# Second normalisation of a fused mixer and mixture-of-experts kernel: where the odd heads' mean and variance are computed

## The chip, the core and the metric

The kernel runs on one core of a Trainium2 chip. The metric is the device time of one execution in microseconds (us). A core has five engines with a queue each: TensorE (PE; its weight loads are shown apart as PEld), VectorE (DVE), ScalarE (ACT), GpSimd (POOL) and SyncE (SP), which here only issues transfers. They run at their own pace and meet at semaphores. A queue is worked off in order: an instruction that waits holds everything behind it on its engine.

## The reference

The input x has 16 batches of 128 rows of 256 numbers. The rows of a batch belong to 16 heads of 8 rows. Two stages follow each other, each added to its input:

```python
x = x + xattn(layernorm(x), k, fside, ctx, ctx)
x = x + ffn(layernorm(x), w_gate, w1, w3, w2)

# xattn, per batch and head, rows i and j of the head, l along 256
kv[i, j] = v[i] * ctx[j]
y[i, j]  = causal_conv(kv[i, j], k[head]) + kv[i, j] * fside[row]
out[j]   = sum over i of y[i, j] * ctx[i]

# layernorm along 256: (x - mean(x)) / sqrt(var(x) + 1e-5)

# ffn, 8 experts, the best 2 of each row
p = softmax(30 * tanh(x @ w_gate / 30))
out = sum over the best 2 experts e of p[e] * (silu(x @ w1[e]) * (x @ w3[e])) @ w2[e]
```

The change concerns the second layernorm, between the two stages.

## The kernel before

One head of all 16 batches, 128 rows of 256, is one tile. The **mixing loop** (t = 0 to 15, written out on every engine, not a loop on the chip) computes one head per step, in a pipeline over the engines:

- ScalarE normalises head t+3 (first layernorm, `normalise`, its moments from `stats` of head t+4 or so: a copy with an accumulated sum, a mean, a square with an accumulated sum, a variance).
- PE transposes the head (`vc_ps`), ScalarE copies it out (`take_vc`), GpSimd forms the products kv of head t+1 in two halves (`products`) and a product u for the skip term (`skip_in`).
- PE convolves each half by matmuls with a Toeplitz matrix (`conv`, two halves m = 0 and 1 with 4 and 8 matmul instructions, into `conv_ps`).
- VectorE multiplies the result by ctx (`z`, `scale_by_c`), sums over i (`mixT`, `sum_i`); PE transposes that back (`mix_rows`); one step later VectorE adds the base to it (`xn`, `add_base`). So step t finishes xn of head t-1.

On xn the second layernorm works, in **pairs** of heads, pair p being heads 2p and 2p+1. On VectorE each head gets `bn_stats` (`moments`, L784) right behind xn and `bn_aggr` (`moments_end`, L797) behind the next base, which leaves mean and variance in `mv2`. ScalarE copies both heads' variance plus epsilon to `ve2` and the negated means to `nm2` (`var2`, L564 and L565, at even t behind `soften`); GpSimd raises ve2 to the power -1/2 (`rstd2_of`, L465, first thing of odd t); ScalarE makes the normalised rows (`make_rows`, L572 and L578) and a copy (`copy_rows`). The rows are routed: PE transposes them and takes the logits, ScalarE does tanh and exp (`soften`), VectorE picks the best two experts (`choose`, even t) and the rows' places among the experts (`place`, odd t, ending with the cast to `dest`, L836), and GpSimd scatters each head's rows twice to a table in HBM (`send`, L472, two indirect transfers a head, behind u of a step). In steps 9 to 12 VectorE also computes the table of the first expert tiles (`table_...`, single-partition instructions such as `past`, L855).

The **order around the change** is written by hand in the loops. On VectorE a step is z and mixT of half 0, xn of the head before, its bn_stats, the multiply into mix_ps and base, bn_aggr, then choose (even t) or place (odd t), then z and mixT of half 1. In the last step's wake the queue goes on with place of pair 5, xn of head 15, its moments, and choose of pair 6. On ScalarE the last pair's variance stands behind tanh and exp of pair 6; on GpSimd the last rstd2 stands ahead of the last 12 scatters (heads 10 to 15).

The **expert stage** takes 39 tiles of 128 rows; tiles 0 to 3 early, on PE between the last mixing work. Tile 4 and the later ones are loaded by SP (`load_tile`, xin) once all scatters have landed; from there PE works tile after tile.

Of the kernel before, what the change touches and what calls it, by code (L numbers as in the profile page):

```python
# [5 lines left out]
P = 128  # L6
# [6 lines left out]
ACT = mybir.ActivationFunctionType  # L13
AX = mybir.AxisListType

LN_EPS = 1e-5
# [4 lines left out]
def xattn_ffn_kernel(nc, x, fside, ctx, k, w_gate, w1, w3, w2, out):  # L21
# [9 lines left out]
    B, D, L = x.shape  # L31
    H = k.shape[0]
# [30 lines left out]
    with ExitStack() as es:  # L63
        def sb(name, shape, dt=F32, scope=es):
            return scope.enter_context(nc.sbuf_tensor(name, shape, dt))

        def sem(name):
            return es.enter_context(nc.semaphore(name))
# [34 lines left out]
        junk = sb("junk", [P, L])  # L103
# [6 lines left out]
        ve2 = sb("ve2", [P, 2])  # L110
        nm2 = sb("nm2", [P, 2])
        rstd2 = sb("rstd2", [P, 2])
        nmr2 = sb("nmr2", [P, 2, 1])
        xT2 = sb("xT2", [P, 2, LB, P])

# [105 lines left out]
        s_kv, s_conv, s_z, s_mixT = sem("s_kv"), sem("s_conv"), sem("s_z"), sem("s_mixT")  # L221
        s_mixps, s_skip, s_base = sem("s_mixps"), sem("s_skip"), sem("s_base")
        s_xn, s_st2, s_mv2 = sem("s_xn"), sem("s_st2"), sem("s_mv2")
        s_ve2, s_nm2, s_rstd2, s_nmr2 = sem("s_ve2"), sem("s_nm2"), sem("s_rstd2"), sem("s_nmr2")
        s_xst = sems("s_xst", 4)
        s_rowA, s_rowB = sem("s_rowA"), sem("s_rowB")
# [26 lines left out]
        def after(eng, s, n):  # L253

            if not (isinstance(n, int) and n <= 0):
                eng.wait_ge(s, n)

        def wait_apart(eng, *waits):

            for s, n in waits:  # L260
                eng.wait_ge(s, n)
            eng.sem_inc(s_apart[eng.engine], 1)
# [150 lines left out]
        def _(pool):  # L413
# [45 lines left out]
                pool.tensor_tensor(u[:, h % 2, :], xhat[:, h % XH, :], cr[:, h % RING, :], ALU.mult).then_inc(s_u, 1)  # L459

            def rstd2_of(p):
                pool.wait_ge(s_ve2, p + 1)
                after(pool, s_nmr2, 2 * p)
                after(pool, s_rowA, 2 * p)
                pool.tensor_tensor(rstd2[:, :], ve2[:, :], neg_half[:, :], ALU.pow).then_inc(s_rstd2, 1)  # L465
# [55 lines left out]
        def _(act):  # L521
# [36 lines left out]

            def var2(p):

                a = 2 * p % 4
                act.wait_ge(s_mv2, 2 * p + 2)
                after(act, s_rstd2, p)
                act.activation(ve2[:, :], mv2[:, a:a + 2, 1], ACT.Copy, bias=LN_EPS).then_inc(s_ve2, 1)  # L564
                act.activation(nm2[:, :], mv2[:, a:a + 2, 0], ACT.Copy, scale=-1.0).then_inc(s_nm2, 1)  # L565

            def make_rows(p):

                act.wait_ge(s_nm2, p + 1)
                act.wait_ge(s_rstd2, p + 1)  # L570
                for a in range(2):
                    act.activation(nmr2[:, a, :], nm2[:, a:a + 1], ACT.Copy, scale=rstd2[:, a:a + 1]).then_inc(s_nmr2, 1)  # L572
                for a in range(2):
                    h = 2 * p + a
                    act.wait_ge(s_nmr2, h + 1)
                    act.wait_ge(s_xn, h + 1)
                    scattered(act, h - SLOTS)
                    act.activation(rows[:, h % SLOTS, 0, 0:L], xn[:, h % 4, :], ACT.Identity, bias=nmr2[:, a, :],  # L578
                                   scale=rstd2[:, a:a + 1]).then_inc(s_rowA, 1)
# [158 lines left out]
        def _(dve):  # L738
# [41 lines left out]

            def moments(h):
                dve.wait_ge(s_xn, h + 1)
                after(dve, s_ve2, h // 2 - 1)
                dve.bn_stats(st2[:, h % 2, :], xn[:, h % 4, :]).then_inc(s_st2, 1)  # L784

            def make_base(h):
# [6 lines left out]
                dve.tensor_tensor(base[:, h % 2, :], mix_ps[:, SKIP], xr[:, h % RING, :], ALU.add).then_inc(s_base, 1)  # L793

            def moments_end(h):
                wait_apart(dve, (s_st2, h + 1))
                dve.bn_aggr(mv2[:, h % 4, :], st2[:, h % 2, :]).then_inc(s_mv2, 1)  # L797

            def choose(p):
# [123 lines left out]
            for t in range(H):  # L923
                scale_by_c(t, 0)
                sum_i(t, 0)
                if t >= 1:
                    add_base(t - 1)
                    moments(t - 1)
                make_base(t)
                if t >= 1:  # L930
                    moments_end(t - 1)
                if t % 2 == 0 and is_pair((t - 4) // 2):
                    choose((t - 4) // 2)
                if t == 2 * EARLY_PAIR + 6:
                    table_full(early_link)
                if t == 2 * EARLY_PAIR + 7:
                    table_past(early_link)
                if t == 2 * EARLY_PAIR + 8:
                    table_early(early_link)
                    assert done_early[0] == TABLE_A_STEPS  # L940
                if t % 2 == 1 and t < H - 1 and is_pair((t - 5) // 2):
                    place((t - 5) // 2)
                    if t == 2 * EARLY_PAIR + 5:
                        dve.wait_ge(s_next, EARLY_PAIR + 1)
                        dve.tensor_tensor(cnt_a[:, :], after_pair(EARLY_PAIR)[0:1, :], region[0:1, :],
                                          ALU.subtract).then_inc(s_setup, 1)
                        dve.wait_ge(s_setup, 12)
                scale_by_c(t, 1)
                sum_i(t, 1)
# [28 lines left out]

            place(PAIRS - 3)
            add_base(H - 1)  # L980
            moments(H - 1)
            moments_end(H - 1)
            meta(0, 0)
            meta(1, 1)
            choose(PAIRS - 2)
# [335 lines left out]
```

## Time and profile before

| | |
|---|---|
| median of 3 runs | 361.44 us (359.94 to 361.93) |
| profiled execution | 362.37 us, span of its trace 360.6 us |
| PE busy | 327.6 us, 91% of the span |
| VectorE busy | 217.0 us, 60% |
| GpSimd busy | 177.1 us, 49% |
| ScalarE busy | 143.5 us, 40% |

The span is the time from the first to the last instruction in the trace; some 1.8 us lie around it. The busy shares are means over two unlike stages. In the stretch from 82.89 to 98.35 us, a pair of steps of the mixing loop, VectorE is busy for 14.87 us of 15.46, PE for 15.23, GpSimd for 13.70 and ScalarE for 9.52. From 176 to 340 us, in the expert stage, PE is busy for all 164 us, VectorE for 68.51, GpSimd for 49.11, ScalarE for 48.23.

In the rows below a timeline line gives the start in us, the duration in us, the engine, the line of the kernel, the operation, out<-in with their shapes, the count, and in brackets how long the engine was idle before and what ended that. Instructions of one engine overlap a little at their ends, and the end of a matmul is modelled. Names in rows have their trailing digits left out: `ve`, `nm` and `st` can be the first or the second layernorm's, which the line tells apart.

### The profile page before, as it was taken

To read this page: it belongs to the slowest core of one execution; us is meant where nothing else is said; L and a number is where in the kernel's file an instruction comes from. 1 tells how busy PE (TensorE), PEld (TensorE's weight loads), DVE (VectorE), ACT (ScalarE), POOL (GpSimd) and SP (SyncE) were. 2 spreads that over 40 slices of the span, in tenths; PEclk is the share of its full clock that TensorE was granted. 3 is DMA by queue.
4 is the path that set the end of the run, shared out by engine and by line. 5 is a ranking of instruction groups with operands and counts; after the bars stand their busy time and mean duration, and the time that the engine had idled before them with its cause. 6 is when DMAs were issued, how large, how long until landed. Compare 5 with 4: busy or idle time off the path is not lost.

```text
span 360.6 us, 6359 instructions
## 1 busy us (share of the span) xinstructions
PE 327.6 (91%) x1463; PEld 231.7 (64%) x1464; DVE 217.0 (60%) x522; ACT 143.5 (40%) x383; POOL 177.1 (49%) x157
## 2 busy tenths in 40 slices
PE   1799899989998899997899999999999999999980
PEld 1444355445544454465788888888888888888860
DVE  3679889998999998574787423432343244323420
ACT  2532867555661425647553222222222222222220
POOL 5447786999879872754223322332233223322331
PEclk9999999989999999999999999999999999999996
DMA  4789976876764212463233233313331323223000
GB/s 132 216 237 356 336 206 195 292 231 174 231 212 135 74 60 58 149 170 70 42 58 56 36 59 58 51 32 58 54 53 36 58 49 44 44 50 58 2 2 0
DMA packets 37896, 39.99 MB, mean 111 GB/s; under 512 B 5360, under 2 KB 32752, under 8 KB 37872
## 3 DMA queue, kind: packets, MB, share of 16 engines
q1 hardware_dynamic: 30288, 30.88, 28.3%
q0 software_dynamic: 7152, 8.43, 13.9%
q10 hardware_dynamic: 432, 0.40, 0.4%
q8 instruction: 10, 0.16, 0.2%
q14 instruction: 14, 0.11, 0.1%
HBM read 26.14 MB, written 16.56 MB: 118 GB/s over the span
## 4 chain that ended last, share of the span: by engine, by line
PE 56%; DVE 16%; issue 10%; SPq 8%; DMA 5%; POOL 1%; ACT 1%; POOLq 1%; DVEq 0%; ACTq 0%
PE conv_ps L1183 27%; PE rank_ps L1230 8%; PE gate_ps L1230 8%; DVE z L763 7%; PE mix_ps L1219 4%; PE conv_ps L1062 3%; DMA xr<-in_x_dram 2%; PE vc_ps L1110 2%; DVE mixT L769 2%; POOL regions L472 1%; SPq L325 1%; PE conv_ps L1161 1%; DVE mix_ps L791 1%; DVE xn L779 1%; SPq L321 1%
## 5 line engine op out<-in xcount | busy, mean ns | idle before, releaser
L507 POOL DMA_INDIRECT out_dram<-ys,idx x39 | 61.9, 1586 | 135.2 <-ACT ys L684 118.8
L1062 PE MATMUL conv_ps<-kv,toep 128*128 128x512 f32 x192 | 91.2, 618 | 1.0 <-ACT bias_pp L619 0.8
L977 DVE COPY gT<-mix_ps 128x512 f32<-128x512 f32 x35 | 24.2, 692 | 92.3 <-PE mix_ps L1219 92.3
L1183 PE MATMUL conv_ps<-W13h,xTh 128*128 (+1 forms) x140 | 63.7, 455 | 1.4 <-DVE xTl L962 1.4
L1062 PEld LDWEIGHTS conv_ps<-kv,toep 128*128 128x128 f32 x192 | 35.9, 197 | 37.9 <-issue 36.7
L449 POOL TENSOR_TENSOR kv<-vcT 128x1024 f32<-128x1024 f32 x30 | 58.1, 1951 | 2.0 <-PE conv_ps L1062 1.8
L1183 PE MATMUL conv_ps<-W13h,xTl 128*128 (+1 forms) x140 | 55.2, 394 | 0.0
L1183 PE MATMUL conv_ps<-W13l,xTh 128*128 (+1 forms) x140 | 55.1, 393 | 0.0
L763 DVE TENSOR_TENSOR z<-conv_ps,vcT 128x1024 f32<-128x1024 f32 x32 | 38.9, 1217 | 6.3 <-PE conv_ps L1062 6.2
L769 DVE TENSOR_REDUCE mixT<-z 128x128 f32<-128x1024 f32 x32 | 39.0, 1220 | 1.1
L472 POOL DMA_INDIRECT regions<-rows,dest x32 | 31.9, 996 | 14.4 <-issue 8.7
L1230 PE MATMUL gate_ps<-W,gT 128*128 (+1 forms) x144 | 34.1, 379 | 0.9 <-DVE gT L977 0.9
L971 DVE TENSOR_TENSOR gated<-act,conv_ps 128x512 f32<-128x512 f32 x38 | 26.0, 687 | 10.7 <-issue 6.9
L1230 PE MATMUL rank_ps<-W,gT 128*128 (+1 forms) x136 | 32.1, 378 | 0.0
L1183 PEld LDWEIGHTS conv_ps<-W13h,xTh 128*128 128x128 f32 x140 | 26.4, 189 | 6.8 <-issue 2.4
L1230 PEld LDWEIGHTS gate_ps<-W,gT 128*128 128x128 f32 x144 | 27.1, 189 | 5.4 <-issue 1.1
L1183 PEld LDWEIGHTS conv_ps<-W13h,xTl 128*128 128x128 f32 x140 | 26.3, 188 | 5.9
L1183 PEld LDWEIGHTS conv_ps<-W13l,xTh 128*128 128x128 f32 x140 | 26.5, 189 | 3.8
L1230 PEld LDWEIGHTS rank_ps<-W,gT 128*128 128x128 f32 x136 | 25.7, 189 | 4.1
L684 ACT ACTIVATE ys<-gate_ps,wt 128x256 f32<-128x256 f32 x18 | 8.6, 476 | 48.6 <-PE gate_ps L1230 48.6
L664 ACT ACTIVATE xTh<-vc_ps 128x256 fp32r<-128x256 f32 x35 | 13.4, 383 | 33.1 <-PE vc_ps L1110 33.0
L684 ACT ACTIVATE ys<-rank_ps,wt 128x256 f32<-128x256 f32 x17 | 8.1, 476 | 44.5 <-PE rank_ps L1230 44.5
(172 smaller groups left out, 450.6 us busy)
## 6 DMA issues: line engine op xcount, KB each, us to landing
W<-in_L_ffn_w_dram SPq DMA_DIRECT2D x24, 512.0 KB, 6.0
xin<-regions SPq DMA_DIRECT2D x39, 129.0 KB, 2.5
xr<-in_x_dram SPq DMA_DIRECT2D x16, 128.0 KB, 3.4
cr<-in_ctx_dram SPq DMA_DIRECT2D x16, 128.0 KB, 3.8
kpad<-in_L_xattn_k_dram SPq DMA_DIRECT2D x16, 128.0 KB, 3.3
toep<-kpad SPq DMA_DIRECT2D x16, 128.0 KB, 3.0
out_dram<-xn SPq DMA_DIRECT2D x16, 128.0 KB, 3.4
regions<-filler SPq DMA_DIRECT2D x12, 129.0 KB, 3.1
```

Source lines behind the costliest of these rows:

```text
L449: pool.tensor_tensor(kv[:, h % 2, m], v.unsqueeze(2).to_broadcast([P, B, NH, NH]), c.unsqueeze(3).to_broadcast([P, B, NH, NH]), ALU.mult). ...
L472: pool.indirect_dma_start(out=regions, out_offset=bass.IndirectOffsetOnAxis(ap=dest[:, h % SLOTS, c:c + 1], axis=0), in_=rows[:, h % SLOTS ...
L507: pool.indirect_dma_start(out=out_rows, out_offset=bass.IndirectOffsetOnAxis(ap=idx[q4][:, :], axis=0), in_=ys[q][:, :], in_offset=None, b ...
L684: act.activation(ys[q][:, :], y[:, 0:L], ACT.Copy, scale=wt[:, q4, :]).then_inc(s_ys, 1)
L763: dve.tensor_tensor(z[:, m], conv_ps[m][:, :].rearrange("p (b j i) -> p b j i", b=B, j=NH), cb.unsqueeze(2).to_broadcast([P, B, NH, NH]), ...
L769: dve.tensor_reduce(mixT[:, h % 2, m, :], z[:, m].rearrange("p b j i -> p (b j) i"), AX.X, ALU.add).then_inc(s_mixT, 1)
L971: dve.tensor_tensor(gated[:, r, :], act1[:, r, :], h3, ALU.mult).then_inc(s_gated, 1)
L977: dve.tensor_copy(gT[:, q].rearrange("p m t -> p (m t)"), g).then_inc(s_gT, 1)
L1062: mm = pe.matmul(conv_ps[m][:, c * 512:(c + 1) * 512], toep[:, h % 3, (m - n) * P:(m - n + 1) * P], kv[:, h % 2, n].rearrange("p b j i -> ...
L1183: mm = pe.matmul(bank, x_part[:, r, m, :], w_part, start=(m == 0 and w_part is high and x_part is xTh), stop=(m == LB - 1 and x_part is xTl))
L1219: mm = pe.transpose(g[:, m * P:(m + 1) * P], gated[:, q, m * P:(m + 1) * P], ident[:, :])
L1230: mm = pe.matmul(y[:, 0:L], gT[:, q, m, :], W2[:, bass.ds(e, 1), m, :], start=(m == 0), stop=(m == KB - 1))
```

## The change

For each pair the even head's moments stay with bn_stats and bn_aggr on VectorE. The odd head's are computed by ScalarE, in `var2`: a copy of xn with accumulated sum, the negated mean from it, a square of xn minus the mean with accumulated sum, the variance plus epsilon from it. var2's two copies from mv2 stay, for one column instead of two, and come first. The new instructions wait for xn of the odd head rather than for its mv2. On VectorE the odd heads' bn_stats and bn_aggr leave the even steps, and those of head 15 leave the queue behind the last step. `rstd2_of` waits for two signals of ve2 a pair, the second from the odd head's variance.

```diff
             def rstd2_of(p):
-                pool.wait_ge(s_ve2, p + 1)
+                pool.wait_ge(s_ve2, 2 * p + 2)
...
             def var2(p):
 
-                a = 2 * p % 4
-                act.wait_ge(s_mv2, 2 * p + 2)
+                h = 2 * p + 1
+                act.wait_ge(s_mv2, p + 1)
                 after(act, s_rstd2, p)
-                act.activation(ve2[:, :], mv2[:, a:a + 2, 1], ACT.Copy, bias=LN_EPS).then_inc(s_ve2, 1)
-                act.activation(nm2[:, :], mv2[:, a:a + 2, 0], ACT.Copy, scale=-1.0).then_inc(s_nm2, 1)
+                act.activation(ve2[:, 0:1], mv2[:, 2 * p % 4, 1:2], ACT.Copy, bias=LN_EPS).then_inc(s_ve2, 1)
+                act.activation(nm2[:, 0:1], mv2[:, 2 * p % 4, 0:1], ACT.Copy, scale=-1.0).then_inc(s_nm2, 1)
+                act.wait_ge(s_xn, h + 1)
+                act.activation(junk[:, :], xn[:, h % 4, :], ACT.Copy, accum_out=sum2[:, :]).then_inc(s_sum2, 1)
+                act.wait_ge(s_sum2, p + 1)
+                act.activation(nm2[:, 1:2], sum2[:, :], ACT.Copy, scale=-1.0 / L).then_inc(s_nm2, 1)
+                act.wait_ge(s_nm2, 2 * p + 2)
+                act.activation(junk[:, :], xn[:, h % 4, :], ACT.Square, bias=nm2[:, 1:2],
+                               accum_out=ssq2[:, :]).then_inc(s_ssq2, 1)
+                act.wait_ge(s_ssq2, p + 1)
+                act.activation(ve2[:, 1:2], ssq2[:, :], ACT.Copy, bias=LN_EPS, scale=1.0 / L).then_inc(s_ve2, 1)
...
                     add_base(t - 1)
-                    moments(t - 1)
+                    if t % 2 == 1:
+                        moments(t - 1)
                 make_base(t)
-                if t >= 1:
+                if t % 2 == 1:
                     moments_end(t - 1)
...
             place(PAIRS - 3)
             add_base(H - 1)
-            moments(H - 1)
-            moments_end(H - 1)
             meta(0, 0)
```

On VectorE, step 6 of the mixing loop, from xn of head 5 to choose, before (xn the second stage's input, esum and best the first of choose):

```order
L779 TENSOR_TENSOR xn<-mix_ps,base 128x256 [waits s_rowA,s_xst1,s_base,s_mixps]
L784 BN_STATS st2<-xn 128x6 [waits s_ve2,s_xn]
L791 TENSOR_TENSOR mix_ps<-mix_ps,cr 128x256 [waits s_mixps,s_skps,s_x0]
L793 TENSOR_TENSOR base<-mix_ps,xr 128x256 [waits s_skip]
L797 BN_AGGR mv2<-st2 128x2 [waits s_st2]
L803 TENSOR_REDUCE esum<-ex 128x2 [waits s_wt,s_ex]
```

and the same stretch of VectorE's queue after the change:

```order
L791 TENSOR_TENSOR xn<-mix_ps,base 128x256 [waits s_rowA,s_xst1,s_base,s_mixps]
L803 TENSOR_TENSOR mix_ps<-mix_ps,cr 128x256 [waits s_mixps,s_skps,s_x0]
L805 TENSOR_TENSOR base<-mix_ps,xr 128x256 [waits s_skip]
L815 TENSOR_REDUCE esum<-ex 128x2 [waits s_wt,s_ex]
L818 MAX best<-ex 128x8 [waits s_ex]
```

The two moments instructions are gone, and the multiply into mix_ps stands right behind xn. In odd steps nothing moves.

On ScalarE, behind the mixing loop, from tanh of pair 6 to the rows of the last pair, before (th and ex are pair 6's, the names with a 2 the last pair's):

```order
L597 ACTIVATE th<-gate_ps 128x16 [waits s_best_at,s_logit]
L600 ACTIVATE ex<-th 128x16 [waits s_th]
L564 ACTIVATE ve2<-mv2 128x2 [waits s_rstd2,s_mv2]
L565 ACTIVATE nm2<-mv2 128x2
L572 ACTIVATE nmr2<-nm2,rstd2 128x1 [waits s_rstd2,s_nm2]
```

and the same place on ScalarE after the change:

```order
L609 ACTIVATE th<-gate_ps 128x16 [waits s_best_at,s_logit]
L612 ACTIVATE ex<-th 128x16 [waits s_th]
L567 ACTIVATE ve2<-mv2 128x1 [waits s_rstd2,s_mv2]
L568 ACTIVATE nm2<-mv2 128x1
L570 ACTIVATE junk,sum2<-xn 128x256 [waits s_xn]
L572 ACTIVATE nm2<-sum2 128x1 [waits s_sum2]
L574 ACTIVATE junk,ssq2<-xn,nm2 128x256 [waits s_nm2]
L577 ACTIVATE ve2<-ssq2 128x1 [waits s_ssq2]
L584 ACTIVATE nmr2<-nm2,rstd2 128x1 [waits s_rstd2,s_nm2]
```

Four instructions, each waiting for the one before it, stand between the small copies and nmr2; the last of them gives the signal that GpSimd's rstd2 waits for. Inside the loop the same four stand behind the small copies of every pair.

## Rows read from the trace of the kernel before

**Rows 1.** Page, chain that ended last: shares by engine.

```profile
PE 56%; DVE 16%; issue 10%; SPq 8%; DMA 5%; POOL 1%; ACT 1%; POOLq 1%; DVEq 0%; ACTq 0%
```

**Rows 2.** Timeline of VectorE, step 6 of the mixing loop.

```profile
62.87 0.41 DVE L779 TENSOR_TENSOR xn<-mix_ps,base 128x256 f32<-128x256 f32 x1
63.31 0.43 DVE L784 BATCH_NORM_STATS2 st<-xn 128x6 f32<-128x256 f32 x1
63.66 0.42 DVE L791 TENSOR_TENSOR mix_ps<-mix_ps,cr 128x256 f32<-128x256 f32 x1
...
64.45 0.17 DVE L797 BATCH_NORM_AGGREGATE mv<-st 128x2 f32<-128x6 f32 x1
64.54 0.14 DVE L803 TENSOR_REDUCE esum<-ex 128x2 f32<-128x16 f32 x1
...
65.47 1.22 DVE L763 TENSOR_TENSOR z<-conv_ps,vcT 128x1024 f32<-128x1024 f32 x1
```

**Rows 3.** Timelines of PE and VectorE: conv, and z behind it.

```profile
47.20 5.40 PE L1062 MATMUL conv_ps<-kv,toep 128*128 128x512 f32 x12
50.91 1.22 DVE L763 TENSOR_TENSOR z<-conv_ps,vcT 128x1024 f32<-128x1024 f32 x1 [0.32 <-PE conv_ps L1062]
61.70 5.40 PE L1062 MATMUL conv_ps<-kv,toep 128*128 128x512 f32 x12
...
82.89 1.23 DVE L763 TENSOR_TENSOR z<-conv_ps,vcT 128x1024 f32<-128x1024 f32 x1 [1.56 <-PE conv_ps L1062]
```

**Rows 4.** Timelines of GpSimd and VectorE, steps 7, 11 and 13.

```profile
71.98 1.94 POOL L449 TENSOR_TENSOR kv<-vcT 128x1024 f32<-128x1024 f32 x1
72.57 1.38 DVE L836 CAST dest<-destf 128x4 int32<-128x4 f32 x1
...
103.62 1.94 POOL L449 TENSOR_TENSOR kv<-vcT 128x1024 f32<-128x1024 f32 x1
104.80 0.80 DVE L855 TENSOR_TENSOR past<-tile_f,upto 1x32 f32<-1x32 f32 x1
...
122.08 0.72 POOL L459 TENSOR_TENSOR u<-xhat,cr 128x256 f32<-128x256 f32 x1
122.66 0.17 DVE L836 CAST dest<-destf 128x4 int32<-128x4 f32 x1
```

**Rows 5.** Timeline of ScalarE, moments of the first layernorm (head 15).

```profile
97.03 0.40 ACT L527 ACTIVATE junk<-xr 128x256 f32<-128x256 f32 x1
...
97.55 0.20 ACT L529 ACTIVATE nm<-sum 128x1 f32<-128x1 f32 x1
97.79 0.51 ACT L531 ACTIVATE junk<-xr,nm 128x256 f32<-128x256 f32 x1
...
98.42 0.20 ACT L534 ACTIVATE ve<-ssq 128x1 f32<-128x1 f32 x1
```

**Rows 6.** Timelines of VectorE, ScalarE, GpSimd and PE, last pair and handover.

```profile
139.79 0.42 DVE L779 TENSOR_TENSOR xn<-mix_ps,base 128x256 f32<-128x256 f32 x1
141.04 0.20 ACT L564 ACTIVATE ve<-mv 128x2 f32<-128x2 f32 x1 [0.24 <-DVE mv L797]
141.32 0.69 POOL L465 TENSOR_TENSOR rstd<-ve,neg_half 128x2 f32<-128x2 f32 x1 [7.57 <-ACT ve L564]
142.19 1.04 POOL L472 DMA_INDIRECT regions<-rows,dest  x1 [0.18 <-issue]
...
156.40 0.96 POOL L472 DMA_INDIRECT regions<-rows,dest  x1 [0.30 <-issue]
...
164.67 0.44 PE L1110 MATMUL vc_ps<-ident,xin 128*128 128x128 f32 x2 [1.27 <-DMA xin<-regions]
```

**Rows 7.** Timelines of GpSimd, ScalarE and PE, steps 3 and 4.

```profile
38.73 1.95 POOL L449 TENSOR_TENSOR kv<-vcT 128x1024 f32<-128x1024 f32 x1
39.59 0.42 ACT L527 ACTIVATE junk<-xr 128x256 f32<-128x256 f32 x1 [1.49 <-DMA xr<-in_x_dram]
43.58 1.88 PE L1062 MATMUL conv_ps<-kv,toep 128*128 128x512 f32 x4
```

More of the change, by code:

```diff
@@ L112, in xattn_ffn_kernel @@
         rstd2 = sb("rstd2", [P, 2])
+        sum2 = sb("sum2", [P, 1])
+        ssq2 = sb("ssq2", [P, 1])
         nmr2 = sb("nmr2", [P, 2, 1])
@@ L223, in xattn_ffn_kernel @@
         s_xn, s_st2, s_mv2 = sem("s_xn"), sem("s_st2"), sem("s_mv2")
+        s_sum2, s_ssq2 = sem("s_sum2"), sem("s_ssq2")
         s_ve2, s_nm2, s_rstd2, s_nmr2 = sem("s_ve2"), sem("s_nm2"), sem("s_rstd2"), sem("s_nmr2")
@@ L559, in var2 @@
             def var2(p):
-                a = 2 * p % 4
-                act.wait_ge(s_mv2, 2 * p + 2)
+                h = 2 * p + 1
+                act.wait_ge(s_mv2, p + 1)
                 after(act, s_rstd2, p)
-                act.activation(ve2[:, :], mv2[:, a:a + 2, 1], ACT.Copy, bias=LN_EPS).then_inc(s_ve2, 1)
-                act.activation(nm2[:, :], mv2[:, a:a + 2, 0], ACT.Copy, scale=-1.0).then_inc(s_nm2, 1)
+                act.activation(ve2[:, 0:1], mv2[:, 2 * p % 4, 1:2], ACT.Copy, bias=LN_EPS).then_inc(s_ve2, 1)
[9 more added lines that the diff above has]
+                act.activation(ve2[:, 1:2], ssq2[:, :], ACT.Copy, bias=LN_EPS, scale=1.0 / L).then_inc(s_ve2, 1)
             def make_rows(p):
-                act.wait_ge(s_nm2, p + 1)
+                act.wait_ge(s_nm2, 2 * p + 2)
                 act.wait_ge(s_rstd2, p + 1)
@@ L782, in moments @@
                 dve.wait_ge(s_xn, h + 1)
-                after(dve, s_ve2, h // 2 - 1)
+                after(dve, s_ve2, h - 2)
                 dve.bn_stats(st2[:, h % 2, :], xn[:, h % 4, :]).then_inc(s_st2, 1)
@@ L795, in moments_end @@
             def moments_end(h):
-                wait_apart(dve, (s_st2, h + 1))
+                wait_apart(dve, (s_st2, h // 2 + 1))
                 dve.bn_aggr(mv2[:, h % 4, :], st2[:, h % 2, :]).then_inc(s_mv2, 1)
```

## The prediction

> **What bounds the kernel now.** I read the chain of work that ended last first, then each engine's timeline over the mixing loop, then over the handover to the experts. The chain is mostly PE, with VectorE second and 10% issue [rows 1]. In order of time it has three parts that matter. From z at 50.91 [rows 3] to the end of the mixing loop it runs down VectorE's queue (z, mixT, xn, moments, base, choose or place, again). In the handover GpSimd's scatters set the pace [rows 6]. Behind it PE works alone through the expert tiles; the change touches nothing there, so only the moment at which that part starts can move. So the sum has two terms: how much earlier the mixing loop ends, and how much later the last pair's variance reaches GpSimd.
>
> I number steps as the loops do: step t finishes xn of head t-1. Odd steps keep their moments on VectorE and run place; even steps lose them and run choose.
>
> **What VectorE gets back in an even step.** In step 6 xn starts at 62.87, bn_stats at 63.31, the multiply into mix_ps at 63.66 [rows 2]. Without bn_stats the multiply needs no result of xn and can follow at the spacing it has now behind bn_stats, 63.66 - 63.31 = 0.35: saved (63.66 - 62.87) - 0.35 = 0.44 us. bn_aggr holds esum back by 64.54 - 64.45 = 0.09. Together 0.53 us a step, less than the busy time of the two instructions, since they overlap their neighbours. Seven such steps and the tail would be over 4 us if all of it reached the path.
>
> **What of it reaches the path.** After choose VectorE needs conv of the same head. In step 4 VectorE was already waiting for it: z started at 50.91, 50.91 - 47.20 = 3.71 us after that conv group started [rows 3]. In step 6 the group starts at 61.70, so z cannot start before 65.41; it did at 65.47 [rows 2, 3]. The 0.53 is therefore cut to 0.06 by PE in step 6. Step 14 has the same instructions on both engines, and I take the same. Step 2 gives nothing, as the chain does not yet run through VectorE, step 4 nothing, because z waited 0.32 for PE and would wait longer, and step 8 nothing, because z waited 1.56 us for PE [rows 3]. Steps 10 and 12 are left, longer by the expert tables' arithmetic, where the whole 0.53 can be gained at first.
>
> Next comes a lock between VectorE and GpSimd. The cast to dest in step 7 took 1.38 us and ended within 0.03 us of GpSimd's kv product (71.98 + 1.94 = 73.92); in step 13 the same cast took 0.17 and began shortly before GpSimd's u ended at 122.80 [rows 4]. In step 11 the table's past took 0.80 for 32 elements and ended 0.04 after the kv product that started at 103.62 [rows 4]. So these small VectorE instructions wait for the GpSimd instruction in hand, and GpSimd's time, not VectorE's, then sets when step 7, 11 and 13 go on. If VectorE arrives 0.53 earlier at past, it still waits for 105.56: the gain of step 10 is gone. If it arrives 0.53 earlier at dest of step 13, at 122.13, it meets u, which started at 122.08, and waits for 122.80: the gain of step 12 is gone. The 0.06 of step 6 goes the same way in step 7. GpSimd itself is not released earlier, since its scatters wait for those casts. The Trainium skill says why ("SBUF — State Buffer", section Who interferes with whom): a cast, or a VectorE instruction with two SBUF inputs beside a reading GpSimd one, needs the port pair the two engines share, and whichever came second blocks for the whole instruction. By that rule, the trace agreeing, no head start shorter than the GpSimd instruction helps. Without it, were the ends above chance, steps 10 and 12 would keep 1.06 us.
>
> Bounds for the loop: nothing below (0), and above five steps at 0.53 = 2.65. I take 0.1, the end to which rows 3 and 4 point.
>
> **What ScalarE takes on.** A pair adds four instructions and two accumulator reads. Their like for the first normalisation stand in the trace, at dependent spacing: copy at 97.03, mean at 97.55, square at 97.79, variance at 98.42 plus 0.20 [rows 5]: 98.62 - 97.03 = 1.59 us. The two small copies of before stay, on one column instead of two. Inside the loop this is nearly hidden: today ScalarE waits there for mv, which comes 64.45 + 0.17 - 62.87 = 1.75 us after xn's start [rows 2]. After the change it starts when xn ends, 0.41 after its start, and is ready 0.41 + 1.59 = 2.00 after it; today's copy to ve2, 0.20 long [rows 6], ends about 0.25 after mv, at 2.00 as well. So instructions queued behind it (stats, take_vc) and GpSimd's rstd2 see no difference.
>
> In step 2 nothing waits for xn, so the added work is late by its whole length. ScalarE idles 1.49 us right behind it, until x of head 7 lands at 39.59 [rows 7], so about 0.1 is left over there. GpSimd gets rstd2 1.6 us later and its kv product, queued behind, ends at 38.73 + 1.95 + 1.6 = 42.28; conv of head 4 starts at 43.58 [rows 7]. So this costs nothing, and becomes a cost if x lands sooner (a rival below).
>
> **The tail, where it is not hidden.** For the last pair the order on ScalarE is tanh and exp of pair 6, then the variance. Today ve2 starts at 141.04 after an idle 0.24, and rstd2 at 141.32 [rows 6]. xn of head 15 ended at 139.79 + 0.42 = 140.21, so after the change ScalarE is the late one: it is free at 141.04 - 0.24 = 140.80, runs the two small copies in about 0.2, then 1.59. That ends between 142.5 and 142.6, against 141.04 + 0.20 = 141.24 now: 1.3 us later. Behind rstd2 GpSimd queues the last 12 scatters, from 142.19 to 156.40, at one interval throughout ((156.40 - 142.19)/11 = 1.29), and behind those come xin of tile 4 and PE, which already waits 1.27 us for it at 164.67 [rows 6]. Nothing in that line has slack, so the 1.3 goes through whole. VectorE's lost bn_stats and bn_aggr free about 0.6 us there for choose, which waits for exp and then for PE, and so gain nothing. Bounds: 0, if something else held the scatters, and 1.59 plus the two copies, 1.8.
>
> **Sum.** 1.3 - 0.1 = +1.2 us. On the profiled execution (362.37 us, span 360.6) that is 363.6; that execution lies 0.9 above the median of the runs, 361.44, so I predict 361.44 + 1.2 = 362.6, within half a per cent (1.8 us), which is about what a measurement of this kernel can tell from no change. This case's own range is 361.7 to 363.4.
>
> **Rivals.**
> - *VectorE's time is carried through.* If conv comes as early as z does and the locks fall elsewhere, steps 6 to 14 give 2.65, and the tail takes 1.3: 361.44 - 1.35 = 360.1. For it: the chain's long stay on VectorE. Against it: 65.41 beside 65.47, and the casts' ends [rows 3, 4]. The Trainium skill leans this way ("Perfetto Trace Analysis", section Optimizing Scalar/DVE Operations): if VectorE is saturated, moving work to ScalarE may make sense. The busy share bears out the condition; that sentence would make the sum this rival's.
> - *A lock is missed.* If step 7's cast falls into a gap of GpSimd, its 1.38 - 0.17 = 1.21 goes and perhaps the 1.56 of step 8 behind it. With the tail: 361.44 + 1.2 - 2.77 = 359.9, down to 358.5 with the first rival's steps. Against it: kv started 0.59 before the cast, and VectorE gains 0.06.
> - *Slower: the cover of step 2 is gone.* ScalarE's 1.49 idle is a wait for a load. If x of head 7 lands earlier, stats of that head, GpSimd's rstd of heads 6 and 7 and the first rows of pair 0 all stand behind the added 1.59, and rows of pair 0 are what PE waits for before conv of head 4. It decides as soon as the load comes over 0.1 us sooner than in this profile; then up to 1.5 is added: 361.44 + 1.2 + 1.5 = 364.1. For it: the chain ran through these very instructions at 40 us. Against it: an earlier load also moves all of it forward.
> - *The change does not do what it says.* The moments of the odd heads stay off VectorE in the built order, so this has no chance worth a number.
>
> **How the numbers follow.** Forecast 0.55, carried through 0.20, missed lock 0.08, slower by step 2 0.17. Faster than 359.6: a quarter of the second and most of the third, 0.11. Slower than 363.25: a fifth of the first and most of the fourth, 0.25. The rest, 0.64, is no change. The range of 359.8 to 364.3 takes in more than half of the carried-through case and of the slow one; some 0.2 is left outside.
>
> **What would show it.** In the changed profile VectorE has 8 bn_stats of xn. z behind choose in steps 6 and 14 waits for conv by some 0.4 us. past of step 11 and dest of steps 7 and 13 end with a GpSimd instruction, the casts longer than 0.17. In the tail rstd2 starts 2.3 to 2.5 us after xn of head 15 ends (now 1.11), and the 12 scatters follow without a new gap. The forecast is wrong if the scatters start no later, measured from xn, or if the loop's end moves by over 1 us.

## The result, and the profile after

The changed kernel takes 362.06 us (median of 20 runs, 360.73 to 364.22), the kernel before 360.91 (20 runs beside them, 359.39 to 362.44). The ratio is 1.0035 with a 95% interval of 1.0018 to 1.0052: a third of a per cent slower, +1.15 us by the medians. Predicted was +1.2 us.

The two profiled executions by themselves say the opposite: the one after took 361.37 us (span 359.6), the one before 362.37 (360.6), since the former lies 0.7 below its kernel's median and the latter 1.5 above. So I compare stretches, and leave the totals to the medians.

The page of the profile after, busy time of each engine, and the shares of the chain that ended last by engine:

```profile
PE 327.7 (91%) x1463; PEld 231.6 (64%) x1464; DVE 214.2 (60%) x506; ACT 154.3 (43%) x431; POOL 176.7 (49%) x157
PE 65%; SPq 8%; issue 8%; DVE 8%; ACT 4%; DMA 3%; POOL 3%; POOLq 1%; DVEq 0%; ACTq 0%
```

VectorE is down to 506 instructions, ScalarE up to 431, and in the chain VectorE's 16% of before [rows 1] have become 8%, while PE has 65%. By the instruction counts (before 522 and 383) the load has moved as the change says: 16 fewer on VectorE, 48 more on ScalarE. The chain is one path through each trace, and in the handover it takes another one after than before (below).

Steps 6 and 7 of the mixing loop after the change, VectorE's and GpSimd's timelines (start, length, engine, line, operation, what it waited for), answering to [rows 2, 4]:

```profile
64.44 1.22 DVE L775 TENSOR_TENSOR z<-conv_ps,vcT 128x1024 f32<-128x1024 f32 x1 [0.38 <-PE conv_ps L1073]
70.98 1.94 POOL L452 TENSOR_TENSOR kv<-vcT 128x1024 f32<-128x1024 f32 x1
71.41 0.15 DVE L844 COPY next_at<-rank_ps 128x8 f32<-128x8 f32 x1
71.53 1.43 DVE L848 CAST dest<-destf 128x4 int32<-128x4 f32 x1
72.87 1.21 DVE L775 TENSOR_TENSOR z<-conv_ps,vcT 128x1024 f32<-128x1024 f32 x1
```

In step 6 z now waits 0.38 us for PE's conv: VectorE came earlier and was not let on. In step 7 the cast to dest takes 1.43 us and ends at 72.96, within 0.04 of the kv product (70.98 + 1.94 = 72.92).

The last pair and the handover after the change, timelines of VectorE, ScalarE, GpSimd and PE, answering to [rows 6]:

```profile
138.17 0.42 DVE L791 TENSOR_TENSOR xn<-mix_ps,base 128x256 f32<-128x256 f32 x1
138.96 0.22 ACT L612 ACTIVATE ex<-th 128x16 f32<-128x16 f32 x1
139.09 0.19 ACT L567 ACTIVATE ve<-mv 128x1 f32<-128x1 f32 x1
139.27 0.40 ACT L570 ACTIVATE junk<-xn 128x256 f32<-128x256 f32 x1
140.03 0.51 ACT L574 ACTIVATE junk<-xn,nm 128x256 f32<-128x256 f32 x1
140.66 0.20 ACT L577 ACTIVATE ve<-ssq 128x1 f32<-128x1 f32 x1
140.94 0.69 POOL L468 TENSOR_TENSOR rstd<-ve,neg_half 128x2 f32<-128x2 f32 x1 [8.76 <-ACT ve L577]
141.81 1.04 POOL L475 DMA_INDIRECT regions<-rows,dest  x1 [0.18 <-issue]
...
155.82 0.96 POOL L475 DMA_INDIRECT regions<-rows,dest  x1 [0.30 <-issue]
143.25 0.66 PE L1091 MATMUL gate_ps<-ident,rows 128*128 128x128 f32 x4 [0.76 <-ACT rows L590]
163.09 0.44 PE L1121 MATMUL vc_ps<-ident,xin 128*128 128x128 f32 x2 [0.60 <-DMA xin<-regions]
165.86 0.47 PE L1194 MATMUL conv_ps<-W13h,xTh 128*128 128x512 f32 x1 [0.60 <-DVE xTl L975]
```

ScalarE needs 139.27 to 140.86 for the last head, 1.59 us as worked out, and rstd2 starts 140.94 - 138.17 = 2.77 us after that head's xn starts; before it was 141.32 - 139.79 = 1.53. The 12 scatters follow at one spacing, as before. Two things are new: PE waits 0.76 us for the rows of the last pair, which it did not before, and its wait for xin of tile 4 is shorter (0.60 against 1.27), with another of 0.60 behind it, for xTl.

### The profile page after: what moved, and what is told of

Its sections match the earlier page's. It is cut to its first block, busy times and chain, and to the rows that moved or that the text cites. A ratio compares the mean times of both kernels' runs of the same rounds, so it can differ in the third digit from the quotient of the medians.

```text
span 359.6 us, 6377 instructions
## 1 busy us (share of the span) xinstructions
PE 327.7 (91%) x1463; PEld 231.6 (64%) x1464; DVE 214.2 (60%) x506; ACT 154.3 (43%) x431; POOL 176.7 (49%) x157
## 3 DMA queue, kind: packets, MB, share of 16 engines
q0 software_dynamic: 7152, 8.43, 13.6%
## 4 chain that ended last, share of the span: by engine, by line
PE 65%; SPq 8%; issue 8%; DVE 8%; ACT 4%; DMA 3%; POOL 3%; POOLq 1%; DVEq 0%; ACTq 0%
PE conv_ps L1194 27%; PE conv_ps L1073 9%; PE rank_ps L1241 8%; PE gate_ps L1241 8%; PE mix_ps L1230 4%; DVE z L775 3%; PE vc_ps L1121 2%; DMA xr<-in_x_dram 2%; SPq L328 1%; DVE mixT L781 1%; SPq L324 1%; SPq L330 1%; PE gate_ps L1099 1%; SPq L323 1%; ACT W13h L299 1%
## 5 line engine op out<-in xcount | busy, mean ns | idle before, releaser
L475 POOL DMA_INDIRECT regions<-rows,dest x32 | 31.7, 989 | 13.8 <-issue 6.6
L1241 PEld LDWEIGHTS gate_ps<-W,gT 128*128 128x128 f32 x144 | 27.1, 189 | 5.4 <-issue 1.1
```

The costliest lines, as they stand in the source:

```text
L475: pool.indirect_dma_start(out=regions, out_offset=bass.IndirectOffsetOnAxis(ap=dest[:, h % SLOTS, c:c + 1], axis=0), in_=rows[:, h % SLOTS ...
L1241: mm = pe.matmul(y[:, 0:L], gT[:, q, m, :], W2[:, bass.ds(e, 1), m, :], start=(m == 0), stop=(m == KB - 1))
```

## The experiments

Each ratio is against runs of the kernel before on the same chip, 12 runs against 29 to 35 (the last one 6 against 11). The ratio and its 95% interval, in brackets, come from the single runs and are not the quotient of the two medians; where the two differ, the interval decides. In the code, ... marks lines left out.

**Only the last pair changed.** An `on_act(p)` decides for each pair whether ScalarE takes its odd head:

```
+        def on_act(p):
+            return p == PAIRS - 1
```

> The kernel before, with the odd head's moments on ScalarE in the last pair alone (pairs 0 to 6 both heads on VectorE as before). Theory A (the prediction's sum: the loop gives about 0.1 us, the tail costs 1.2 us): the whole loss is here, +1.2 us, 362.1, ratio 1.0033. Theory B (the loop gives 1.0 to 2.6 us and the tail costs 2.2 to 3.8): +2.2 to +3.8 us, ratio 1.006 to 1.010. Theory C (ScalarE's added work in the loop costs the 1.15 us, and the later rows of the last pair cost nothing, because the handover has another bound): 0.0 us, ratio 1.000.

362.04 us against 361.02 (+1.02), ratio 1.0015 (0.9992 to 1.0039). Theory B is excluded; the interval does not part A (1.0033) from C (1.000), and the ratio lies midway, while the difference of the medians is nearer A's. The trace has rstd2 at 140.46, 2.77 us after the last xn, as with the whole change.

**All pairs changed but the last.**

```
+            return p < PAIRS - 1
```

> The changed kernel, with both heads of the last pair on VectorE as before (pairs 0 to 6 as changed). Theory A: the loop's own gain, -0.1 us with bounds 0 and -0.6, ratio 0.998 to 1.000. Theory B: -1.0 to -2.6 us, ratio 0.993 to 0.997. Theory C: +1.2 us, ratio 1.003.

360.91 against 361.02 (-0.11), ratio 1.0006 (0.9977 to 1.0036): near A's figure, B excluded, C's 1.003 still inside the interval. Timelines of VectorE and GpSimd, the last xn and the last rstd2:

```profile
137.88 0.42 DVE L810 TENSOR_TENSOR xn<-mix_ps,base 128x256 f32<-128x256 f32 x1
139.45 0.69 POOL L480 TENSOR_TENSOR rstd<-ve,neg_half 128x2 f32<-128x2 f32 x1 [7.59 <-ACT ve L581]
```

The distance is back at 1.57 us, and by the medians so is the time. Seven of the eight pairs bring nothing that can be measured. That they do no harm either, against theory C, is borne out by the last run below: it has ScalarE's added work in every pair and a ratio of 0.9927, against 0.9965 for two of its edits without that work.

**VectorE loaded as before.**

```
                     if t % 2 == 1:
                         moments(t - 1)
+                    else:
+                        dve.wait_ge(s_xn, t)
+                        dve.bn_stats(spare[:, t // 2, :], xn[:, (t - 1) % 4, :])
```

> The changed kernel, and in each even step from 2 to 14 VectorE also computes bn_stats of the odd head into a tile that nobody reads, 0.44 us with its issue: VectorE is loaded nearly as before while ScalarE keeps its added work and the tail stays as changed. Theory A (VectorE's saving in the loop reaches the end by 0.1 us only): 0 to +0.3 us against the changed kernel, so +1.2 to +1.5 us against the kernel before, ratio 1.003 to 1.004. Theory B (the saving is carried through, and a dearer tail ate it): +1.0 to +2.6 against the changed kernel, +2.2 to +3.8 against the one before, ratio 1.006 to 1.010.

362.08 against 361.02, ratio 1.0029 (1.0006 to 1.0052), what the changed kernel has. Giving seven bn_stats back to VectorE (the bn_aggr stay away) costs nothing that can be measured, so having taken them away gained nothing. B is excluded a third time.

**No cast to dest.**

```
-                dve.tensor_reduce(destf[:, :, :], hpos[:, :, :, :], AX.X, ALU.add).then_inc(s_destf, 1)
-                dve.tensor_copy(after_pair(p), ranks(p)[:, 2, :]).then_inc(s_next, 1)
-                dve.wait_ge(s_destf, p + 1)
...
-                dve.tensor_copy(dest[:, s:s + 2, :], destf[:, :, :]).then_inc(s_dest, 1)
+                with nc.allow_low_precision(reason="small whole numbers"):
+                    dve.tensor_reduce(dest[:, s:s + 2, :], hpos[:, :, :, :], AX.X, ALU.add).then_inc(s_dest, 1)
+                dve.tensor_copy(after_pair(p), ranks(p)[:, 2, :]).then_inc(s_next, 1)
```

> The changed kernel, but place() sums straight into the int32 dest, so the fp32 destf and the cast to dest on VectorE are gone (8 casts, 0.17 us each where nothing beside them runs; 1.43, 1.09 and 0.56 us in steps 7, 9 and 13 of the profile after). Theory A's lock (the cast itself, as a form of VectorE instruction, stands still until GpSimd's running product ends; the reduction in front of it does not): those 2.6 us of stall go, and what reaches the end is bounded by the z and conv behind it, -0.3 to -1.5 us against the changed kernel, so ratio 0.999 to 1.0025 against the one before. Rival D (whatever instruction VectorE has there stands still, or the freed time is swallowed by TensorE): the reduction into dest takes over the length, 0 to -0.3 us against the changed kernel, ratio 1.0025 to 1.0035.

360.45 against 361.02, ratio 0.9986 (0.9961 to 1.0011), clear of the changed kernel's 1.0018 and up. The lock is real, and the ratios (0.9986 against 1.0035) put it at more than a microsecond. The edit also takes the casts' own 0.17 us off the queue, but step 7 alone shows the stall: from z of step 6 to z of step 7 VectorE took 72.87 - 64.44 = 8.43 us and takes 7.05 here. Steps 7 and 9, GpSimd and VectorE:

```profile
70.61 1.95 POOL L452 TENSOR_TENSOR kv<-vcT 128x1024 f32<-128x1024 f32 x1
71.06 0.19 DVE L846 TENSOR_REDUCE dest<-hpos 128x4 int32<-128x32 f32 x1
85.46 0.19 DVE L846 TENSOR_REDUCE dest<-hpos 128x4 int32<-128x32 f32 x1
85.75 2.22 DVE L957 TENSOR_TENSOR cnt_a<-next_at,region 1x8 int32<-1x8 f32 x1
86.01 1.94 POOL L452 TENSOR_TENSOR kv<-vcT 128x1024 f32<-128x1024 f32 x1
```

In step 7 the reduction runs its 0.19 us in the middle of the same product on which the cast stood still. In step 9 the next in line, cnt_a, takes the stall over: 8 elements in 2.22 us, ending 0.02 after kv. So Theory A's lock holds in step 7 and rival D in step 9.

**The scatters of head 10 ahead of the last rstd2.**

```
+            for h in range(H - 6, H - 6 + 1):
+                send(h)
             rstd2_of(PAIRS - 1)
-            for h in range(H - 6, H):
+            for h in range(H - 6 + 1, H):
                 send(h)
```

> The changed kernel, with the two scatters of head 10 on GpSimd put ahead of the last rstd2 (they need only earlier rows, and GpSimd sits idle there for 8.76 us), so that 10 scatters of 1.27 us follow it instead of 12 and the last ends up to 2.5 us earlier. Theory S (as the prediction has it: the scatters alone set when the experts' tiles start): -1.2 us against the changed kernel, 360.8, ratio 1.000 against the one before. Theory R (the rows on ScalarE, TensorE's transposes of them and the early tiles set it): 0 us, ratio 1.003. Theory T (both lines end within 0.2 us of each other): 0 to -0.2 us, ratio 1.0025 to 1.003.

362.99 against 361.53, ratio 1.0046 (1.0023 to 1.0068). Theory S, the prediction's own reading, is excluded: the last scatter starts 15.65 us after the last xn instead of 17.65, and nothing is gained. The edit also had a price that I had not foreseen: head 10's scatters wait for a dest of their own, so rstd2 came 3.16 us after the last xn instead of 2.77, and PE waited 1.19 us for the rows.

**TensorE's early tile ahead of the last rows.**

```
+            early_h3(1, 0)
             transpose_rows(PAIRS - 1)
             transpose_x(2, 0)
-            early_h3(1, 0)
             logits(PAIRS - 1)
```

> The changed kernel, with TensorE's early_h3(1, 0) ahead of the transposes of the last pair's rows, so that the 0.76 us which TensorE waits for those rows in the profile after are covered. Theory S: 0 us against the changed kernel, ratio 1.003 against the one before. Theory R: -0.5 to -0.8 us, ratio 1.001 to 1.0015. Theory T: 0 to -0.2 us, ratio 1.0025 to 1.003.

362.28 against 361.53, ratio 1.0030 (1.0011 to 1.0048): the figure of theories T and S; R's lies at the edge of the interval. PE's timeline:

```profile
142.72 0.66 PE L1091 MATMUL gate_ps<-ident,rows 128*128 128x128 f32 x4
144.27 1.06 PE L1099 MATMUL gate_ps<-wg,xT 128*128 128x8 f32 x8 [0.68 <-ACT xT L602]
163.27 0.44 PE L1121 MATMUL vc_ps<-ident,xin 128*128 128x128 f32 x2 [1.31 <-DMA xin<-regions]
```

The wait for the rows is gone, and comes back as 0.68 for xT, a copy made from those rows, and as 1.31 for xin, where it was 0.60.

**Both edits.**

> The changed kernel with both edits, head 10's scatters ahead of rstd2 and early_h3(1, 0) ahead of the transposes of the last rows. Theory S: -1.2 us against the changed kernel, ratio 1.000 against the one before. Theory R: -0.5 to -0.8 us, ratio 1.001 to 1.0015. Theory T (the two lines are tied and both were late by the change): more than the two edits apart give together, -0.7 to -1.2 us, ratio 1.000 to 1.001.

362.57 against 361.53, ratio 1.0032 (1.0007 to 1.0057). Theory S is excluded, and theory T's -0.7 to -1.2 did not come; only the edge of the interval reaches it, while R's figure lies inside. GpSimd's and PE's timelines, and the list of SyncE's queue waits (line, waited for; us in total, times, longest):

```profile
138.59 1.04 POOL L475 DMA_INDIRECT regions<-rows,dest  x1 [6.87 <-DVE dest L850]
140.91 0.72 POOL L468 TENSOR_TENSOR rstd<-ve,neg_half 128x2 f32<-128x2 f32 x1
153.40 0.96 POOL L475 DMA_INDIRECT regions<-rows,dest  x1 [0.30 <-issue]
163.30 0.44 PE L1123 MATMUL vc_ps<-ident,xin 128*128 128x128 f32 x2 [0.82 <-DMA xin<-regions]
SPq L402 <- DMA regions<-filler: 0.6, 1, 0.6
```

Measured from the last xn the scatters end 2.0 us earlier than with the change alone, but xin of tile 4 now stands behind the filler DMAs. Those are issued once the ranks of the last pair are known, which come by way of its rows, transposes and logits. So more than one line leads from that rstd2 to the experts, and shortening one shows the next. It was also no clean test, since rstd2 was held back here too (3.17 us after xn).

**No stall in steps 7, 9 and 13.** All pairs but the last as changed, no cast, and

```
+                if p == EARLY_PAIR:
+                    dve.tensor_tensor(cnt_a[:, :], ranks(p)[0:1, 2, :], region[0:1, :],
+                                      ALU.subtract).then_inc(s_setup, 1)
...
-                        dve.wait_ge(s_next, EARLY_PAIR + 1)
-                        dve.tensor_tensor(cnt_a[:, :], after_pair(EARLY_PAIR)[0:1, :], region[0:1, :],
-                                          ALU.subtract).then_inc(s_setup, 1)
```

> The changed kernel with the last pair's moments both on VectorE (as in the run of all but the last pair), no cast to dest (as in the run without it), and the counts cnt_a computed from the ranks in PSUM instead of from their copy in SBUF, ahead of that copy. Theory A's lock, sharpened by the run without the cast (where cnt_a, with both inputs in SBUF, took 2.22 us instead of 0.15 beside GpSimd's product, while the reduction from SBUF and the instructions with an input in PSUM did not stand still): no VectorE instruction of steps 7, 9 and 13 stands still, the 1.4, 1.1 and 0.5 us there all go, -2.0 to -3.0 us against the run of all but the last pair, 358 to 359, ratio 0.992 to 0.995 against the kernel before. Rival D (the next instruction in line takes the stall over, or TensorE swallows the gain): -1.0 us or less against that run, 359.9 or more, ratio 0.997 or more.

360.12 against 361.53, ratio 0.9986 (0.9961 to 1.0010): rival D's figure, not A's. VectorE and GpSimd in steps 9 and 10:

```profile
85.77 0.14 DVE L867 TENSOR_TENSOR cnt_a<-rank_ps,region 1x8 int32<-1x8 f32 x1
91.35 3.86 POOL L464 TENSOR_TENSOR kv<-vcT 128x1024 f32<-128x1024 f32 x2
93.19 2.07 DVE L880 TENSOR_SCALAR full_s<-cnt_a 1x8 int32<-1x8 int32 x1
95.16 0.73 POOL L474 TENSOR_TENSOR u<-xhat,cr 128x256 f32<-128x256 f32 x1
95.30 0.63 DVE L881 TENSOR_TENSOR_SCAN upto<-one_row,full_s 1x8 f32<-1x8 f32 x1
```

With an input in PSUM cnt_a takes 0.14. But VectorE, now further ahead, runs into the products of step 10: full_s stands until kv ends at 95.21, the scan until u ends at 95.89.

**The kernel before without those stalls.** Both heads on VectorE, the same two edits.

> The kernel before (both heads on VectorE) with the two edits of the run without the lock: no cast to dest, cnt_a from the ranks in PSUM. It says what VectorE's saved time is worth once the stalls in steps 7, 9 and 13 no longer swallow it. Theory L (the prediction's step (c): the lock swallowed it): slower than the run without the lock by 0.5 to 1.0 us, ratio 0.9995 to 1.0015 against the kernel before. Theory P (TensorE's conv and its waits for z in the even steps swallow it, lock or no lock): the same as that run within 0.3 us, ratio 0.997 to 0.999.

359.64 against 361.01, ratio 0.9965 (0.9944 to 0.9985): faster than the kernel before, and not slower than the run above (which was measured on another chip). Theory L's figure is excluded, theory P's lies in the interval. What swallows VectorE's saving is less simple than P, though. VectorE's timeline here, z of step 5 and of step 7:

```profile
56.20 1.22 DVE L763 TENSOR_TENSOR z<-conv_ps,vcT 128x1024 f32<-128x1024 f32 x1
70.63 1.22 DVE L763 TENSOR_TENSOR z<-conv_ps,vcT 128x1024 f32<-128x1024 f32 x1
```

The same two in the run without those stalls in which ScalarE has the odd heads:

```profile
57.02 1.22 DVE L794 TENSOR_TENSOR z<-conv_ps,vcT 128x1024 f32<-128x1024 f32 x1
71.41 1.22 DVE L794 TENSOR_TENSOR z<-conv_ps,vcT 128x1024 f32<-128x1024 f32 x1
```

And in the run further below with the heads exchanged and without the stalls:

```profile
56.15 1.22 DVE L776 TENSOR_TENSOR z<-conv_ps,vcT 128x1024 f32<-128x1024 f32 x1
70.40 1.22 DVE L776 TENSOR_TENSOR z<-conv_ps,vcT 128x1024 f32<-128x1024 f32 x1
```

A pair takes 14.43 us with all its moments on VectorE, 14.39 with the odd head's gone, 14.25 with the even head's gone: of some 0.5 us saved, 0.04 or 0.18 arrive here, because z waits for conv. In the next pair 0.26 and 0.47 arrive, by the same starts (85.42, 85.94, 84.72). But in step 10 full_s takes 1.59 us in this kernel and 2.07 in the other two: whoever comes earlier waits longer. By z of step 11 nothing is left of the head start in the one run and 0.2 us in the other. Behind it some comes through after all: from z of step 5 to the last xn the three traces take 80.17, 79.75 and 79.63 us, so 0.4 and 0.5 us arrive at the end of the loop, of the five times 0.53 on offer. These are single traces; the times of the runs do not show it.

**The heads exchanged.** In all pairs ScalarE takes the even head, which is complete a step earlier, VectorE the odd one:

```
-                h = 2 * p + 1
+                h = 2 * p
...
-                    if t % 2 == 1:
+                    if t % 2 == 0:
                         moments(t - 1)
```

> The changed kernel with the heads of a pair exchanged: ScalarE takes the moments of the even head, which is complete a step earlier, and VectorE those of the odd head. VectorE saves as much (16 instructions less than before), ScalarE does as much, but the last head's variance is as early as before. Theory A (the whole 1.1 us of the change is the later variance of the last head): 0.0 to -0.3 us against the kernel before, ratio 0.999 to 1.000. Rival E (ScalarE's added work itself, in the loop or in the tail, costs it, whichever head it is for): +0.8 to +1.2 us, ratio 1.002 to 1.0035.

360.70 against 361.01, ratio 1.0005 (0.9982 to 1.0029). The time is nearer A's figure, but the expectation's premise failed, so this settles little. ScalarE, GpSimd and the last xn:

```profile
137.26 0.42 DVE L792 TENSOR_TENSOR xn<-mix_ps,base 128x256 f32<-128x256 f32 x1
137.83 0.19 ACT L610 ACTIVATE th<-gate_ps 128x16 f32<-128x16 f32 x1 [2.77 <-PE gate_ps L1102]
138.17 0.40 ACT L568 ACTIVATE junk<-xn 128x256 f32<-128x256 f32 x1
139.93 0.69 POOL L468 TENSOR_TENSOR rstd<-ve,neg_half 128x2 f32<-128x2 f32 x1 [8.93 <-ACT ve L577]
```

The even head was complete, but on ScalarE its moments are queued behind th, which waits 2.77 us for PE. rstd2 is 2.67 us behind xn, late as before the exchange. Why the time is nonetheless nearer the kernel before than the changed one is not shown; the intervals of this run and of the changed kernel overlap.

**The heads exchanged, without the stalls.**

> The kernel with the heads exchanged, without the cast to dest and with cnt_a from the ranks in PSUM. Theory A with theory L: the loop's stalls go and VectorE's saving, which here lies in the odd steps, comes through, -1.5 to -2.5 us against the kernel before, ratio 0.993 to 0.996. Theory A with theory P: as the run without the lock, -0.5 to -1.2 us, ratio 0.997 to 0.999. Rival E: no better than the kernel before, ratio 1.000 or more.

359.86 against 361.01, ratio 0.9968 (0.9946 to 0.9991): as the kernel before without the stalls, theory A with theory P. Its rstd2 is late too (2.90).

**And the last even head's moments ahead of th.**

```
+            var2_even(PAIRS - 1)
             soften(PAIRS - 2)
-            var2(PAIRS - 1)
+            var2_odd(PAIRS - 1)
```

> The kernel with the heads exchanged and without the lock, with one move on ScalarE: the even head's moments of the last pair stand ahead of the th and ex of pair 6 instead of behind them. In the run with the heads exchanged they stood behind (th 137.83, junk 138.17, ve 139.67), so that rstd2 of the last pair came 2.67 us after its last xn began, as late as with the change (2.77) and not as early as before (1.53), although ScalarE had been idle for 2.77 us ahead of th. Theory A (the tail pays for the time at which that rstd2 runs, and for nothing else): rstd2 1.5 to 1.6 us after xn, the tail 1.0 us shorter, -1.0 us against the run with the heads exchanged and no lock, 358.8, ratio 0.993 to 0.995 against the kernel before. Rival E (ScalarE's work or another line of the handover sets it): no change against that run, ratio 0.9965 to 0.998.

359.66 against 362.02, ratio 0.9927 (0.9900 to 0.9954): at the lower end of theory A's figure, rival E excluded. ScalarE, GpSimd and the last xn:

```profile
136.44 0.41 ACT L570 ACTIVATE junk<-xn 128x256 f32<-128x256 f32 x1
138.52 0.42 DVE L798 TENSOR_TENSOR xn<-mix_ps,base 128x256 f32<-128x256 f32 x1
139.31 0.19 ACT L615 ACTIVATE th<-gate_ps 128x16 f32<-128x16 f32 x1 [1.27 <-PE gate_ps L1107]
140.04 0.69 POOL L468 TENSOR_TENSOR rstd<-ve,neg_half 128x2 f32<-128x2 f32 x1 [7.60 <-ACT ve L582]
```

The same work on ScalarE now fits into the wait for PE, and rstd2 comes 1.52 us after xn. This kernel beats both: 2.4 us less than the one before by the medians, and the whole of its interval below the changed kernel's. Against the run without this move (0.9946 to 0.9991) the intervals overlap; by the traces the tail is 0.7 us shorter.

## Why the prediction was right, and where it was not

**The tail.** Take as its length the time from the start of the last xn to the first matmul of the second expert tile behind the handover. In the timelines of PE, before and after, that matmul is

```profile
171.40 0.47 PE L1183 MATMUL conv_ps<-W13h,xTh 128*128 128x512 f32 x1 [1.38 <-DVE xTl L962]
170.48 0.47 PE L1194 MATMUL conv_ps<-W13h,xTh 128*128 128x512 f32 x1 [1.38 <-DVE xTl L975]
```

so the tail grew from 31.61 to 32.31 us in this pair of traces. The kernels fall into two groups. With rstd2 1.52 to 1.57 us behind xn (before, all but the last pair, the two without stalls that have the last pair on VectorE, and the last run) the tail takes 31.2 to 31.7, mean 31.5. With rstd2 2.67 to 2.98 behind (after, last pair only, VectorE loaded, no cast, early tile first, and the two with the heads exchanged) it takes 32.3 to 32.6, mean 32.4. The two with rstd2 held back to 3.16 and 3.17 take 32.9 and 32.8. So the cause is the one predicted, the later variance of the last head, and the 2.3 to 2.5 us that were to lie between the end of xn and rstd2 are 140.94 - 138.59 = 2.35.

The step that failed is "Nothing in that line has slack, so the 1.3 goes through whole". Of 1.24 us at rstd2 about 0.9 arrive by the means of the groups, 0.7 in the pair before and after: the term of 1.3 was too large by a third of a microsecond or more. That the sum came within 0.05 of the medians is luck: the traces' own sum is 0.9 - 0.1 = 0.8, and the interval of the ratio runs from 0.65 to 1.9 us.

And "GpSimd's scatters set the pace" took one of several lines for the only one. The scatters do start later (the last one 17.65 us after xn instead of 16.61), and SyncE issues the load of tile 4 22.62 us after it instead of 21.15; but in the profile after that load lands in 2.3 us instead of 3.7, and PE's first matmul on it comes 24.92 us after xn, before 24.88. The chain that ended last in the profile after does not touch the scatters. From rstd2 it runs over the rows, PE's early tiles and ScalarE's copies of the expert weights (W13h, 1.99 us for two) to xTh of tile 4, on ScalarE before and after:

```profile
165.79 0.38 ACT L664 ACTIVATE xTh<-vc_ps 128x256 fp32r<-128x256 f32 x1
164.88 0.38 ACT L676 ACTIVATE xTh<-vc_ps 128x256 fp32r<-128x256 f32 x1
```

That is 26.00 and 26.71 us after the last xn, the same 0.7; in the first group of kernels it starts 25.6 to 26.0 us after it, in the second 26.6 to 26.9, with the scatters thinned 27.1. That fits with the thinned scatters having brought nothing. The prediction could have seen that there are other lines in [rows 6]: a wait of 1.27 us at the end of one line says only that the others are up to 1.27 us shorter, and how much the change makes those late too has to be counted.

**The loop.** The gain of 0.1, in place of the 2.65 of the rival that carries VectorE's time through, holds: -0.11 us by the medians without the last pair, no gain lost when VectorE is loaded again. The traces say it more sharply. From z of step 5 (half 1 here and in the next steps) to that of step 7 and on to that of step 9 VectorE takes 15.77 and 15.61 us where only the last pair is changed, and 15.75 and 15.59 where all but the last are: 0.02 of 0.53 us a pair. The signs announced came: z in steps 6 and 14 waits 0.38 and 0.39 us for conv, the casts of steps 7 and 13 take 1.43 and 0.56, and past of step 11 ends 0.05 after a GpSimd product (u, not kv as forecast). The cast of step 9, which took 0.17 in the profile before and which the prediction did not name, took 1.09.

The Trainium skill ("Perfetto Trace Analysis", Optimizing Scalar/DVE Operations) says that with a saturated VectorE offloading some work to ScalarE may make sense. Here it did not, and the measurement decides: seven pairs' worth of moments moved off VectorE gave -0.11 us, with an interval that holds zero. One announced sign of error did come by its letter: the last xn starts at 138.17 instead of 139.79. But z of step 4 was 0.98 earlier already, since loads landed sooner, and the rest is 0.64 us, no more than what kernels with the same work in these steps differ by (88.88 us from z of step 4 to the last xn before, 88.09 in the run with the last pair changed alone).

**The lock.** It stood where the prediction put it, and the runs without stalls sharpen it: on VectorE a cast, a subtraction of two SBUF operands, a shift and a scan stood still beside GpSimd's products, a reduction and the same cnt_a with one operand in PSUM did not. The Trainium skill ("SBUF — State Buffer", Who interferes with whom) says that a reduction never contends on this chip, and that an instruction with both inputs in SBUF does with a GpSimd instruction that reads SBUF; the traces agree, 0.19 and 0.14 us against 2.22 for the subtraction. What the prediction lacked is that the lock's own cost could be taken out, 1.4 us by the medians, more than the change moved.

**The slower rival by step 2** had its condition met: x of head 7 landed so that ScalarE's row at that place starts at 38.60 instead of 39.59 [rows 7]. Nothing was lost there, as ScalarE still idled 0.41 us behind the added work. In the traces of all but the last pair and of no stall no idle was left, but the row starts 3.56 and 3.50 us behind the same row of head 6, against 3.38 to 3.59 in the three kernels without that work, so a loss of 1.5 us is not to be seen there either.

What stays open: how much of the tail hangs on each of its lines, since the one test of the scatters also held rstd2 back, and what VectorE's saving would bring if the stalls of steps 10 and 11 were gone as well (full_s, the scan, past); no run here removed those.

## What to carry to other kernels

Before moving work off a busy engine, ask for each place where it goes what is late next, and treat the last pass through the loop as a place of its own: there nothing hides a longer chain of dependent instructions. Give the slower engine the half that is complete first, and put it on that engine's queue ahead of its waits, not behind them. A small instruction that takes ten times its length can be worth more than a large one that is merely busy: two small edits to its operands and its form brought 1.4 us here, the 16 moments instructions taken off VectorE nothing that could be measured.

## What the runs showed of the hardware that was not expected

In most of the traces one group of 12 conv matmuls takes 7.09 us in place of 5.40, and not always the same one: the group at 77.48 in the profile before, the one near 92 in the profile after and four others, the one at 108 to 109 in two more. Two windows of the profile after (busy us and instruction count of PE, PEld, DVE, ACT and POOL, then PE's granted clock, DMA share, GB/s):

```profile
76.40:82.00 5.60, 5.60 (x17) 2.68 (x18) 5.00 (x16) 3.71 (x17) 5.30 (x4) 1.00 0.78 250
92.10:99.20 7.10, 7.10 (x16) 3.08 (x16) 5.58 (x18) 3.51 (x16) 6.61 (x6) 0.76 0.63 200
```

In the second the granted clock is 0.76 of full speed on average, between the two levels, 2.4 and 1.2 GHz: part of the stretch ran at the lower one (single matmuls of 1.06 us in place of 0.59). Ahead of both groups PE had idled for mixT and then run the same small matmuls; the idle time was 1.03 us ahead of the group at 76.48 and 1.15 ahead of that at 92.10. What made the clock fall in one and not in the other is not shown. In the trace before it is the group at 77.48 that takes 7.09, which is why z of step 8 waited 1.56 us there [rows 3] and 0.22 after; the prediction read that wait as one that stays. So 1.7 us at one place of two traces can be nobody's doing, and a comparison of one step should be checked against the same step of a third trace.
